# A two-layer graph network: row numbers loaded first, loops over two turns, a third ScalarE tile in even turns of layer 0

### Which function is being tuned?

```python
def reference(x, src, dst, edge_attr_64, edge_weight1, L0_gnn_W, ...):
    def _L0_gnn_ref(x, edge_index, edge_attr, W, b, eps):
        msg = jax.nn.relu(x[src] + edge_attr)
        agg = jax.ops.segment_sum(msg, dst, num_segments=x.shape[0])
        h = (1.0 + eps) * x + agg
        return jax.nn.relu(h @ W.T + b)

    def _L1_gnn_ref(h, e, src, dst, W1, b1, W2, b2):
        x = jnp.concatenate([h[src], h[dst], e], axis=1)
        m = jax.nn.relu(x @ W1 + b1) @ W2 + b2
        return jax.ops.segment_sum(m, dst, num_segments=h.shape[0])

    x = _layernorm(x + _L0_gnn_ref(x, edge_index, edge_attr_64, L0_gnn_W, L0_gnn_b, L0_gnn_eps), axis=-1)
    x = _layernorm(x + _L1_gnn_ref(x, edge_weight1, src, dst, L1_gnn_W1, L1_gnn_b1, L1_gnn_W2, L1_gnn_b2), axis=-1)
    return x
```

### Which lines change?

Three parts. The two DMAs that bring the numbers of the row-wise tiles are issued ahead of the other input loads on ScalarE's queue. The loop over 28 turns on ScalarE, VectorE and TensorE becomes a loop over 14 pairs with both turns written out (GpSimd's and SyncE's already were). In layer 0 the last tile of group 2 is copied by columns by ScalarE instead of gathered, in even turns only; ScalarE's chunks of groups 2, 4 and 6 are spread over steps 0-1, 2-3 and 4-5, four to a step, in odd turns too (there without group 2). The rest passes the turn's parity along.

```diff
--- before.py
+++ after.py
@@ -41,8 +41,10 @@
 
 VEC_PICKED = ({3: (0, 0, 0, 1, 1, 1, 2, 2), 5: (2, 3, 3, 3, 3, 4, 4, 4)},
               {3: (0, 0, 0, 1, 1, 1, 2, 2), 5: (2, 3, 3, 3, 3, 4, 4, 4)})
-ACT_PICKED = ({4: (0, 0, 0, 1, 1, 1, 2, 2), 6: (2, 3, 3, 3, 4, 4, 4, 5)},
+ACT_PICKED = ({2: (0, 0, 0, 0, 1, 1, 1, 1), 4: (2, 2, 2, 2, 3, 3, 3, 3), 6: (4, 4, 4, 4, 5, 5, 5, 5)},
               {6: (0, 0, 1, 1, 2, 2, 3, 3)})
+
+EVEN_ONLY = ((2,), ())
 
 ROWS_OF = ((1, TILES - 1), (5, TILES - 2))
 ROWS = P
@@ -271,8 +273,11 @@
 
             return hotT[0:WIN, u % 2].bitcast(I32)
 
-        def tiles_gathered(layer, u):
-            return TILES - 1 if u in PICKED[layer] else TILES
+        def is_picked(layer, u, odd):
+            return u in PICKED[layer] and (odd == 0 or u not in EVEN_ONLY[layer])
+
+        def tiles_gathered(layer, u, odd):
+            return TILES - 1 if is_picked(layer, u, odd) else TILES
 
         def batch_v(dram, s):
             return dram[bass.ds(s * BATCH, BATCH), :].rearrange("(p c) d -> p c d", p=P)
@@ -302,14 +307,19 @@
             eng.reg_alu(start, start, N_PAD, op=ALU.min)
             return eng.snap(start, min_val=0, max_val=N_PAD)
 
-        def pick_columns(eng, copy, picked_here, layer, t, step):
+        def pick_columns(eng, copy, picked_here, layer, t, odd, step):
 
             for u, steps in picked_here[layer].items():
                 for c, at in enumerate(steps):
                     if at != step:
                         continue
+                    if not is_picked(layer, u, odd):
+                        if c + 1 == len(steps):
+
+                            eng.sem_inc(picked[u], 1)
+                        continue
                     edges_of = range(c * CHUNK, (c + 1) * CHUNK)
-                    places = [eng.alloc_register(f"place{layer}_{u}_{e}") for e in edges_of]
+                    places = [eng.alloc_register(f"place{next(reg_no)}") for _ in edges_of]
                     eng.load(places, pick_off[SLOTS[u]:SLOTS[u] + 1, bass.ds(t * P + c * CHUNK, CHUNK)])
                     cols = [tables[layer].bitcast(U8)[
                         :, bass.ds(eng.snap(place, donate=True, min_val=0, max_val=4 * (N - 1), out_of_modulus=4), 4)
@@ -324,6 +334,7 @@
         ALL_STORED = 16 * (1 + 2 * BATCHES)
 
         row_no = itertools.count()
+        reg_no = itertools.count()
         start_regs = {nc.sync.engine: nc.sync.alloc_register("window_start")}
 
         def carry_wait(eng):
@@ -345,20 +356,22 @@
 
 
             with eng.Fori(0, n_pass) as k:
-                with eng.Fori(0, TURNS) as t:
-                    own = turn_no(eng, k, t)
-                    m = turn_no(eng, k + n_pass, t) if layer else own
-                    body(k, t, m, own)
-                    last = k + 1 >= n_pass
-                    _, (before, after) = nc.values_load_multi_w_load_instructions(
-                        batches_final[:, bass.ds(t, 1), 0:2].rearrange("o t n -> o (t n)"), [eng.engine],
-                        min_val=0, max_val=BATCHES)
-                    first = eng.snap(before * last, min_val=0, max_val=BATCHES)
-                    end = eng.snap(after * last, min_val=0, max_val=BATCHES)
-                    with eng.If(end > first):
-                        with eng.Fori(first, end) as s:
-                            batch(s, s + layer * BATCHES, m)
-                        carry_wait(eng)
+                with eng.Fori(0, TURNS // 2) as pair:
+                    for odd in range(2):
+                        t = pair * 2 + odd
+                        own = turn_no(eng, k, t)
+                        m = turn_no(eng, k + n_pass, t) if layer else own
+                        body(k, t, m, own, odd)
+                        last = k + 1 >= n_pass
+                        _, (before, after) = nc.values_load_multi_w_load_instructions(
+                            batches_final[:, bass.ds(t, 1), 0:2].rearrange("o t n -> o (t n)"), [eng.engine],
+                            min_val=0, max_val=BATCHES)
+                        first = eng.snap(before * last, min_val=0, max_val=BATCHES)
+                        end = eng.snap(after * last, min_val=0, max_val=BATCHES)
+                        with eng.If(end > first):
+                            with eng.Fori(first, end) as s:
+                                batch(s, s + layer * BATCHES, m)
+                            carry_wait(eng)
                 if after_pass:
                     after_pass(k)
 
@@ -480,7 +493,7 @@
                 def gather_turn(t, turn, groups):
                     m = turn_no(pool, k, t)
                     for u in range(groups):
-                        tiles = tiles_gathered(layer, u)
+                        tiles = tiles_gathered(layer, u, turn)
                         if turn and u == ROWS_OF[layer][0]:
                             gather_group(table, m, u, tiles - 1)
                         else:
@@ -512,16 +525,16 @@
             act.sem_inc(AT_kept, 1)
             next_batch = act.alloc_register("next_batch")
 
+            for (g, j), nodes in zip(ROWS_OF, row_src):
+                act.dma_start(nodes.rearrange("o (t e) -> o t e", t=ROW_TURNS),
+                              src_row.rearrange("o (t two u j p) -> o t two u j p", two=2, u=RING, j=TILES, p=P)[:, :, 1, g, j, :]
+                              ).then_inc(row_src_in, 16)
             act.dma_start(dst_rows, dst.rearrange("(h p e) -> p h e", h=2, p=HALF)).then_inc(rows_in, 16)
             act.dma_start(dst_i[:], dst_cols_in).then_inc(dst_in, 16)
             for u, i in SLOTS.items():
                 act.dma_start(pick_src[:, i, :],
                               src_row.rearrange("o (t u j p) -> (o t) u j p", u=RING, j=TILES, p=P)[:, u, TILES - 1, :]
                               ).then_inc(pick_src_in, 16)
-            for (g, j), nodes in zip(ROWS_OF, row_src):
-                act.dma_start(nodes.rearrange("o (t e) -> o t e", t=ROW_TURNS),
-                              src_row.rearrange("o (t two u j p) -> o t two u j p", two=2, u=RING, j=TILES, p=P)[:, :, 1, g, j, :]
-                              ).then_inc(row_src_in, 16)
             act.dma_start(eps_in[D:2 * D], eps.to_broadcast([D, 1])).then_inc(weights_in, 16)
             act.dma_start(W_in[:], W.unsqueeze(1).to_broadcast([D, 2, D])).then_inc(weights_in, 16)
             act.dma_start(b_in[:], b.unsqueeze(1).to_broadcast([1, BLK, D])).then_inc(weights_in, 16)
@@ -568,10 +581,10 @@
             def copy_column(out, col):
                 return act.activation(out, col, ACT.Copy)
 
-            def turn0(k, t, m, own):
+            def turn0(k, t, m, own, odd):
                 for u in range(RING):
                     relu(m, u)
-                    pick_columns(act, copy_column, ACT_PICKED, 0, t, u)
+                    pick_columns(act, copy_column, ACT_PICKED, 0, t, odd, u)
 
             def batch0(s, c, m):
 
@@ -613,13 +626,13 @@
                 act.activation(hotT[0:WIN, u % 2], hotT[0:WIN, u % 2], ACT.Relu, bias=ones[0:WIN, 0:1], scale=-1.0
                                ).then_inc(hotT_made[u], 1)
 
-            def turn1(k, t, m, own):
+            def turn1(k, t, m, own, odd):
                 make_hotT(t, own, 0)
                 for u in range(RING):
                     if u + 1 < RING:
                         make_hotT(t, own, u + 1)
                     relu(m, u)
-                    pick_columns(act, copy_column, ACT_PICKED, 1, t, u)
+                    pick_columns(act, copy_column, ACT_PICKED, 1, t, odd, u)
 
             def window_on(k):
                 act.wait_ge(window_moved, n_pass + k + 2)
@@ -679,33 +692,35 @@
                                    start=layer == 1, stop=layer == 1 or r == BLK - 1)
                 mm.then_inc(proj_done, 1)
 
-            def lift_attr(m, u):
+            def lift_attr(m, u, odd):
                 pe.wait_ge(attr_in[u], m * 16)
 
                 v, c = last_user(u, m)
                 pe.wait_ge(added[v], c)
-                gathered_cols = tiles_gathered(0, u) * D
+                gathered_cols = tiles_gathered(0, u, odd) * D
                 mm = pe.matmul(z_ps[u % 2][:, 0:gathered_cols], ident[:], attr[:, u, 0:gathered_cols],
                                start=True, stop=True)
-                if u in PICKED[0]:
+                if is_picked(0, u, odd):
                     mm = pe.matmul(z_ps[u % 2][:, gathered_cols:], ident[:], attr[:, u, gathered_cols:],
                                    start=True, stop=False)
                 mm.then_inc(attr_up[u], 1)
 
-            def lift_picked(m, u):
-
+            def lift_picked(layer, m, u, odd):
+                if not is_picked(layer, u, odd):
+                    pe.sem_inc(picked_up[u], 1)
+                    return
                 pe.wait_ge(picked[u], m)
                 pe.matmul(z_ps[u % 2][:, (TILES - 1) * D:TILES * D], turned[:, SLOTS[u], :], ident[0:D, 0:D],
```

(38 more changed lines are left out.)

### Where does the old version spend its time?

How to read it: one execution, slowest core, us unless ns; L and a number is a source line. 1 busy time by engine, 2 the same in 40 slices (tenths; PEclk the granted TensorE clock), 3 DMA queues, 4 the chain that set the end, 5 groups by cost and what they waited for, 6 DMA issues and landing times.

```text
span 3723.2 us, 84171 instructions
## 1 busy us (share of the span) xinstructions
PE 2306.5 (62%) x11195; PEld 1933.8 (52%) x11196; DVE 1845.5 (50%) x16430; ACT 1928.4 (52%) x11760; POOL 2741.3 (74%) x2912
## 2 busy tenths in 40 slices
PE   3555655565555665656566666666766756676666
PEld 2443444444444444444466656655756656566565
DVE  5454545555454545445444444454545445454454
ACT  4463645555464545455454555554645555464554
POOL 5777777777777777777477777777777777777774
PEclk7666666656666666666555656565565565655556
DMA  4222222222222222222132333333333333233332
GB/s 110 70 63 58 65 65 67 60 67 64 67 63 64 67 67 60 65 66 67 39 79 70 78 74 73 79 79 74 79 75 80 76 75 83 69 81 76 79 74 60
DMA packets 248020, 263.04 MB, mean 71 GB/s; under 512 B 145144, under 2 KB 156404, under 8 KB 247320
## 3 DMA queue, kind: packets, MB, share of 16 engines
q0 software_dynamic: 92928, 95.34, 14.4%
q1 hardware_dynamic: 140600, 137.60, 12.8%
q10 hardware_dynamic: 13856, 24.85, 2.1%
HBM read 243.68 MB, written 12.93 MB: 69 GB/s over the span
## 4 chain that ended last, share of the span: by engine, by line
POOL 49%; issue 23%; DVE 8%; PE 7%; SPq 5%; DVEq 4%; ACT 2%; DMA 1%; ACTq 1%; POOLq 0%
POOL gat L472 49%; DVE turned L320 5%; SPq L379 3%; PE z_ps L745 2%; PE sum_ps L665 2%; DVEq L313 2%; DVEq L318 1%; PE z_ps L678 1%; SPq L376 1%; DVEq L353 1%; ACT attr L613 0%; ACT attr L610 0%; DVE x_b L902 0%; PE z_ps L698 0%; DMA idx<-in_src 0%
## 5 line engine op out<-in xcount | busy, mean ns | idle before, releaser
L472 POOL DMA_INDIRECT gat<-A_dram,idx x1466 | 1383.2, 944 | 486.2 <-issue 485.9
L472 POOL DMA_INDIRECT gat<-in_x,idx x1438 | 1357.1, 944 | 460.0 <-issue 437.9
L665 PE MATMUL sum_ps<-hot,msg 128*64 128x96 f32 (+1 forms) x6272 | 1026.4, 351 | 565.5 <-ACT msg L554 552.0
L320 DVE COPY turned<-nodes 64x1 f32 x14336 | 975.1, 149 | 717.2 <-issue 709.1
L665 PEld LDWEIGHTS sum_ps<-hot,msg 128*64 128x64 f32 (+1 forms) x6272 | 933.2, 216 | 662.9 <-ACT msg L554 643.1
L569 ACT ACTIVATE turned<-nodes 64x1 f32 x10752 | 1064.6, 186 | 334.0 <-issue 328.2
L745 PE MATMUL z_ps<-B_win,attr 97*128 97x64 f32 x3136 | 657.3, 398 | 450.7 <-ACT attr L613 450.4
L745 PEld LDWEIGHTS z_ps<-B_win,attr 97*128 97x128 f32 x3136 | 624.1, 305 | 490.9 <-ACT attr L613 281.7
L554 ACT ACTIVATE msg<-gat 128x512 f32<-128x512 f32 x392 | 246.1, 628 | 617.7 <-DVE gat L914 448.9
L849 DVE TENSOR_TENSOR hot<-dst_rel,wide_ps 128x768 f32<-128x768 f32 x392 | 367.1, 942 | 302.0 <-issue 302.0
L911 DVE TENSOR_TENSOR gat<-z_ps,gat 128x512 f32<-128x512 f32 x392 | 255.8, 653 | 489.6 <-PE z_ps L698 200.7
(11 more groups left out here) (84 smaller groups left out, 772.5 us busy)
## 6 DMA issues: line engine op xcount, KB each, us to landing
attr<-in_dst_row SPq DMA_DIRECT2D x196, 384.0 KB
attr<-in_ea SPq DMA_DIRECT2D x196, 256.0 KB
rows_b<-in_x SPq DMA_DIRECT2D x1792, 0.2 KB
rows_b<-A_dram SPq DMA_DIRECT2D x1792, 0.2 KB
gat<-A_dram,idx POOLq DMA_INDIRECT x1466
gat<-in_x,idx POOLq DMA_INDIRECT x1438
idx<-in_src SPq DMA_DIRECT2D x395, 4.0 KB
B_win<-B_dram SPq DMA_DIRECT2D x196, 24.0 KB
```

What stands on the lines that cost most here:

```text
L320: ins = copy(turned[:, SLOTS[u], e:e + 1], col)
L472: pool.indirect_dma_start(out=gat[:, u, j * D:(j + 1) * D], out_offset=None, in_=table[:, :], in_offset=bass.IndirectOffsetOnAxis(ap=idx[: ...
L665: mm = pe.matmul(sum_ps[u % 2][0:rows, 0:WIN], msg[:, u, j, 0:rows], hot[:, u, j, :], start=(j == 0), stop=(j == TILES - 1))
```

### How long did it take before?

| | |
|---|---|
| median of 3 runs | 3728.43 us (3722.22 to 3728.67) |
| profiled execution: time / span | 3725.0 us / 3723.2 us |
| POOL busy | 2741.3 us (74%), 2912 instructions |
| ACT busy | 1928.4 us (52%) |
| DVE busy | 1845.5 us (50%) |
| PE busy | 2306.5 us (62%), granted clock 0.611 of full speed |
| chain that ended last | POOL 49%, issue 23%, DVE 8%, PE 7%, SyncE's queue 5% |
| wait of POOL's gathers | issue 923.8 us in 2901 waits; DMA of idx 22.4 us in 3 |

### What happened to the run time?

Change in run time: +7.6%.

The changed kernel takes 4009.62 us (median of 4 runs, 4008.19 to 4010.84) against 3727.37 us (4 runs): ratio 1.0761, 95% interval [1.0747, 1.0775], 282 us slower.

A forecast was written before the change was run, and what follows sets the result against it. The prediction took layer 0's serial chain through ScalarE's column copies as the bound, with layer 1 still gather-bound. A pair costs 28 us less 5 and 3, so 20 us, times 14 = 280 us, less 8 us: 4000 us, range 3900 to 4060.

The forecast's parts named there:

- The bound and the direction: Layer 0: the serial chain behind the gathers, with little room, becomes the bound and GpSimd waits for msg; slower 0.92.
- The strongest way to the other side: Layer 0: copies hide in ScalarE's idle time, GpSimd stays the bound, 3704 us; chance of faster 0.06.
- The cost of a step: ScalarE in layer 0: four chunks make a step at least 8.9 us, 11 us where the next group needs them.
- The 0.8 us ahead of a step's first chunk: ScalarE, layer 0: 0.8 us counted within each four-chunk step's 0.63 + 0.8 + 4 x 1.95 - 0.4 = 8.9 us.
- the 2.17 us in its place: ScalarE before groups 2, 4, 6: idle 2.17 us while lift and add follow the copies, so 11 us a step.
- What a pair costs: Two turns of layer 0: about 11 us odd plus 17 even, 28, less 5 slack and perhaps 3 branch: 20 us more.
- The 5 us of slack: Layer 0: VectorE's one wait for a gather, 5.20 us in 128.6 us, taken as room: 5 us off each pair.
- The step that failed: Loop over turns, layer 0: each pair saves a loop branch, perhaps 3 us off the pair's added time.
- The sum over the layer: Layer 0: 20 us more a pair, times 14, makes 280 us.
- The last 8 us: Layer 1 and the start: 8 us taken off, though layer 1 keeps its work and its gather bound.

### Why was the prediction right, and which of its terms were off?

**Main cause.** A step is the time from one ReLU of ScalarE to the next (seven groups make a turn), a pair is two turns with the batch between or behind them, and a boundary is the time from the last ReLU of a turn to the first of the next. Layer 0 has two parties: GpSimd, which gathers (1.25 us for each tile), and the serial chain of ReLU, column copies, lift on TensorE, addition on VectorE, next ReLU. Before, the chain needed little less than the gathers: in two turns and their batch, 128.6 us, VectorE waited once for a gather, 5.20 us. The change gives ScalarE four chunks of 16 columns (1.57 us each and 0.38 us between two) in steps 0 to 5 of an even turn and in steps 2 to 5 of an odd one, so that such a step lasts 8 to 10 us where it lasted 5 to 9, and the same stretch takes 150.2 us. GpSimd, relieved of 14 gathers, waits 252.7 us for free buffers. Layer 0 ends 282.3 us later, the kernel takes 282 us more. Without the third tile and with the old steps the kernel took 3719.66 us; with the new steps alone 3938.07 us; with the third tile alone 3865.8 us; with the third tile but none of its copies 3707.18 us.

**The bound and the direction: right.** The prediction said that the chain behind the gathers had some 5 us of room in a pair of turns and would become the bound. The waits of POOL for msg, none before and 252.7 us after, show it. The strongest way to the other side, copies hidden in ScalarE's idle time, is what the busy share suggests (52% before): with the same number of ScalarE instructions and the same busy time the new steps alone cost 218 us. Idle time at one place of a chain does not take work at another: the odd turn's first two steps took 6.2 and 6.6 us with three chunks of ScalarE each and 6.3 and 7.1 us with none, as VectorE's own three chunks set their length, while the last step grew from 5.0 to 9.7 us with four chunks where it had one.

**The cost of a step: right, mostly somewhat high.** Forecast were 8.9 us for a step with four chunks (its own sum gives 8.8) and 11 us where the next group needs them. Measured were 8.1 to 9.4 and 9.7 to 10.0 us. Two terms were too large. The 0.8 us ahead of a step's first chunk is there only behind a ReLU that had to wait (0.82 to 1.12 us), and not in the steps between. The wait for lift and addition is 1.67 us; the 2.17 us in its place came from a step that was bound by VectorE, which was busy with four chunks of its own and began its addition with no idle time:

```profile
1048.58 1.10 DVE L320 COPY turned<-nodes 64x1 f32 x16 [0.98 <-issue]
1049.70 0.62 DVE L911 TENSOR_TENSOR gat<-z_ps,gat 128x448 f32<-128x448 f32 x1
```

The Trainium skill, "ScalarE: Activation LUTs", section "What ACT_TABLE_LOAD costs", gives 186 ns and 0.833 ns for each column to an ACTIVATE without pointer operands, and some 93 ns of overlap back to back; the trace agrees: 186 ns mean, 1.57 us for 16, so 98 ns each. A copy of one column is nearly all fixed cost.

**What a pair costs: 20 us forecast, 21.6 measured in the middle of layer 0, with terms that cancel.** The odd turn grew from 41.9 to 51.6 us between first and last ReLU (9.7, forecast 11). The even turn grew from 43.9 to 55.9 us (12.0, forecast 17 less 5 of slack). Both parts of the latter were mis-sized. The 5 us of slack was VectorE's wait for the gather ahead of group 6; in the odd turn before it, where no gather was late, VectorE waited at the same place 3.24 us for the lift:

```profile
1062.62 0.62 DVE L911 TENSOR_TENSOR gat<-z_ps,gat 128x448 f32<-128x448 f32 x1 [3.24 <-PE z_ps L698]
```

So the late gather lengthened the step by 2.0 us (7.0 us against 5.0 us in the odd turn), and the room was 2 us, not 5. Counted without it the even turn's steps grew by 14.0 us, not 17. The two errors of 3 us cancel, which is luck.

**The step that failed: what the pairs of turns save.** The prediction took 3 us off each pair for the loop branch that is no longer there. The size is right where no batch stands between the turns, but most of the saved branches lie where a batch hides them. VectorE's idle time ahead of its first one-hot compare of a turn shows it in the changed kernel:

```profile
1079.54 0.95 DVE L864 TENSOR_TENSOR hot<-dst_rel,wide_ps 128x768 f32<-128x768 f32 x1 [5.95 <-issue]
117.75 0.95 DVE L864 TENSOR_TENSOR hot<-dst_rel,wide_ps 128x768 f32<-128x768 f32 x1 [3.19 <-issue]
191.05 0.95 DVE L864 TENSOR_TENSOR hot<-dst_rel,wide_ps 128x768 f32<-128x768 f32 x1 [3.26 <-issue]
1004.68 0.95 DVE L864 TENSOR_TENSOR hot<-dst_rel,wide_ps 128x768 f32<-128x768 f32 x1 [0.27 <-issue]
```

The first two are without a batch, with the loop's own branch (odd to even turn) and without it (even to odd); the last two are behind a batch, with the branch and without it. Each time some 3 us go. Without a batch they reach the chain: the boundary takes 10.2 us without the branch and 12.9 to 13.1 us with it, where both kinds took 11.9 to 13.5 us before. Behind a batch VectorE then waits for TensorE instead (10.25 us and not 7.25), and the boundary takes 29.8 to 30.0 us with the branch or without. Only 4 of the 14 branches that layer 0 saves lie where there is no batch. In the middle pair both turns' boundaries together stayed the same: 12.2 and 30.5 us before, 12.9 and 29.8 us after. Summed up, with written-out pairs and the old copies, the idle time falls from 130.2 us to 83.8 us between 60 and 1800 us, and in layer 1, between 1900 and 3700 us, from 154.6 to 90.2 us. In layer 1 it buys nothing, as the gathers bound: 1829.1 us from first to last gather with pairs and 1829.0 without. The Trainium skill, "Runtime: NRT & Kernel Launch", section "Instruction fetch mechanics", says that a taken branch out of the fetched window stalls an engine until the code is there; the smaller idle time is in line with it, though no run here separates the fetch from the rest of the turn's start.

**The sum over the layer: 280 us forecast, 279 measured, with errors that cancel.** From the first ReLU (51.43 us, and 54.71 us after) to the first gather of layer 1 (1858.4 and 2140.7 us) layer 0 takes 1807 and 2086 us, or 129.1 and 149.0 us for each of 14 pairs: 19.9 us more on average, where the pair in the middle shows 21.6 us. The turns themselves grew by 20.5 us a pair: not all were alike before, as three of the 28 took 48 to 52 us where the others took 41 to 45. The rest went down by some 0.6 us a pair: the four boundaries without batch and without branch take 41 us together where they took 50. So the forecast of 20 us was right for the average, but not by its own terms. The last 8 us, taken off for layer 1 and the start, are not in the result: layer 1 took 1830.2 us against 1829.0 us, and what the early row numbers save (6.1 us with that part alone) is GpSimd's time, which no longer bounds layer 0; the first ReLU even comes 3.3 us later.

**TensorE's clock.** In the pair of turns the granted clock fell from 0.64 to 0.58, and in the even turn it was 0.53; 16 matmuls of the segment sum at an odd turn's end took 2.82 us where they had taken 1.84 us. That accounts for the 0.7 us by which the boundary behind them grew. It is a companion and not the main cause: with the new steps alone the granted clock over the span was 0.609, against 0.611 before, and the kernel still lost 210 us (3938.07 - 3728.31). The four executions of the changed kernel had granted clocks from 0.589 to 0.612, and their times lie within 2.7 us.

**What stays open.** The costs of the new steps (218 us) and of the third tile (146 us), each against 3719.66 us, add up to more than both together (290 us). In part this follows from the steps: with the old steps the third tile makes two steps of 14.1 us, with the new ones none over 10. No run split it further. The new steps both put more chunks into late steps and end group 4's copies just ahead of its use; no run separates the two. Nor was a placement sought that carries the third tile at less cost.

### What carries over to other kernels?

When work moves from the bounding engine to one that shows 50% idle, don't compare busy shares: find the wait that closes last in one period and add the new work to the steps of the chain in which it will stand. Compare that wait with the one at the same place in a period where the producer is not late: of the 5.20 us here only 2.0 us were room. With so little room, 64 more columns (7.8 us) in each even turn already cost 50 us more than the kernel that gathers the tile (3769.52 us against 3719.66 us).

The place of work in a period counts as much as its amount. The same 256 columns a turn cost nothing while six of the 16 chunks stood in steps that another engine made 6 to 7 us long anyway and the last step held one chunk; they cost 218 us once those steps were empty and the last held four. Fill the steps that another engine already makes long, and look for the engine that sets each step's length before moving work out of it.

### What did the runs show of the hardware?

- A column copy of 64 x 1 costs ScalarE 98 ns in a run of 16 and VectorE 69 ns (1.10 us for 16), but each chunk of 16 also costs 0.38 us on ScalarE and 0.87 to 0.98 us on VectorE in which the engine is idle while the profile shows no releaser; with it the two are alike, 1.95 us and about 2.0 us.
- A loop branch less between two turns took some 3 us of VectorE's idle time at the turn's start (6.0 to 3.2 us, behind a batch 3.3 to 0.3 us). It shortened the chain by 2.7 us where VectorE's start was the last wait, and by nothing behind a batch, where TensorE came last, or while the gathers bound.
